# A fused perceiver block on one Trainium2 core: the low parts of the attention probabilities are transposed by two DMA transposes of 512 columns instead of one of 1024

## The chip, the cores and the metric

One core of one Trainium2 chip (trn2) runs the whole block in one launch. The metric is the device time of one execution in microseconds (us). A second figure, the span, runs from the first to the last profiled instruction of the program.

## What is computed

The input x has 2 sequences of 128 tokens with 256 features, the context 2 sequences of 2048 keys with 128 features. Three residual blocks follow each other: a cross attention over the context with 16 query heads in 8 groups, a causal self attention with 16 heads, and a mixture of 8 experts. The change lies in the cross attention alone:

```python
q = (text_hidden @ Wq)...            # 16 heads of 128
k = (vision_tokens @ Wk)...          # 8 groups, each for two heads
scores = jnp.einsum('bhtd,bhsd->bhts', q, k) / scale
attn = jax.nn.softmax(scores, axis=-1)
out = jnp.einsum('bhts,bhsd->bhtd', attn, v)
return out.reshape(...) @ Wo
```

## The kernel before

**Pairs.** The cross attention runs over 16 pairs: one sequence with one group, which is two heads (h = 0, 1). A pair has 2 x 2048 scores for each of the 128 tokens. `each_pair(body)` calls each engine's `body(m)` for m = 0 to 18. In step m TensorE computes the scores of pair m in eight blocks of 512 keys (L1169 to L1171, three matmuls each, since both factors are split into a high and a low part). Between them it sums the probabilities times the context for an earlier pair. This sum is called u (L1197 to L1199, again three matmuls for each of 16 blocks of 128 keys). Block 0 of u of pair p starts at the end of step p + 1, the rest follows in step p + 2. Later steps also carry parts of the self attention, the experts follow after the last pair.

**Quarters.** The scores of a pair are handled in four quarters q of 1024 keys: head q // 2, half q % 2. A quarter goes through this chain:

1. VectorE adds the mask to the scores of 512 keys and keeps the row maximum (L1482).
2. ScalarE takes the exponential of the quarter in place (L1273). Then it writes its rounding to float16, the high part, into `p16[:, q, 0, :]` (`high_p16`, L1280) and counts `p16_hi_ready`.
3. GpSimd subtracts the high part from the exponential and writes the rest, the low part, into `p16[:, q, 1, :]` (`low_p16`, L1050). It does this in two instructions of 512 keys. Only the second counts `p16_lo_ready`.
4. SyncE (SP) issues two DMA transposes, `turn(a, q, 0)` for the high part and `turn(a, q, 1)` for the low part (L962), each of 128 x 1024 float16 values. They write `pT16`, where the keys lie on partitions, as TensorE needs them. Each adds 16 to the semaphore `turned[q]` when it has landed.

`pT16` has two buffers (pairs alternate), `p16` has one. So ScalarE's `high_p16` of a pair waits until both transposes of the quarter before it in this place have landed (`turned[q]`), and the high transpose of pair a waits until TensorE has read pair a - 2.

**SP's queue.** SP takes its instructions in order and waits in order: for each quarter the high transpose, then the low one, 128 in all. Six loads of w_qkv (L967, one ahead of quarters 0 and 2 of pairs 5 to 7) and four of gu (L970, ahead of pairs 10 to 13) stand between them. The queue holds no other work from pair 0 to the end of pair 15. After it stand the experts' weights (L991 and on).

**Who waits for the transposes.** TensorE waits at two places of a pair's u, ahead of block 0 for quarters 0 and 2, and ahead of block 8 for quarters 1 and 3 (L1190 to L1192). ScalarE waits in `high_p16` (L1279). VectorE and GpSimd don't.

Of the kernel before, what the change touches and what calls it, by code (L numbers as in the profile page):

```python
# [13 lines left out]
def perceiver_block(nc, x, ctx, ctxT, mask, Wq, WkT, WvT, Wo, w_qkv, w_out, q_gain, router_wT_, router_b,  # L14
# [3 lines left out]
    ALU, ACT, AX = mybir.AluOpType, mybir.ActivationFunctionType, mybir.AxisListType  # L18
    P = 128
# [6 lines left out]
    KB = KEYS // P  # L26
    PAIRS = B * G
# [19 lines left out]
    with es:  # L47
# [84 lines left out]
        QUARTER = KEYS // 2  # L132
# [12 lines left out]
        pT16 = sb("pT16", [P, 2, 2, KB, 2 * P], f16, r_p())  # L145

        scores = sb("scores", [P, 2, KEYS], f32, r_sm())

        p16 = sb("p16", [P, 4, 2, QUARTER], f16, r_pt())
# [122 lines left out]
        turned = [sem(f"turned{q}") for q in range(4)]  # L272
# [231 lines left out]
        def act_step(act, name, b):  # L504
            def copy_out(wait_for, dst, src, done):
                act.wait_ge(s_(wait_for), b + 1)
                act.activation(dst, src, ACT.Copy).then_inc(s_(done), 1)

            if name == "hT1":
                copy_out("hT1_pe", hT1[b][:, :], bank(A_BANK, DC * P), "hT1_ready")  # L510
            elif name == "sq":
                act.wait_ge(s_("qk_pe"), b + 1)
                act.activation(sq[b][:, :], bank(B_BANK), ACT.Square).then_inc(s_("squares"), 1)
            elif name == "qk":
                act.wait_ge(s_("qk_pe"), b + 1)
                act.activation(qk_c[b][:, :], bank(B_BANK), ACT.Copy).then_inc(s_("qk_copied"), 1)
            elif name == "v":
                act.wait_ge(s_("v_pe"), b + 1)
                act.wait_ge(s_("qkz_clear"), b + 1)
                v_v = bank(A_BANK, D).rearrange("p (n two d) -> p n two d", two=2, d=SD)  # L520
                for odd in range(2):
                    dst = vz[b][:, odd, :].rearrange("p (n two d) -> p n two d", two=2, d=SD)
                    last = act.activation(dst[:, :, odd, :], v_v[:, :, odd, :], ACT.Copy)
                last.then_inc(s_("v_ready"), 1)
            elif name == "qkTa":
                copy_out("qkTa_pe", qkT[b][:, 0:4, :], bank(A_BANK), "qkTa_ready")
            elif name == "qkTb":
                copy_out("qkTb_pe", qkT[b][:, 4:6, :], bank(B_BANK, 2 * P), "qkTb_ready")
            elif name[0] == "S":
                g = int(name[1])  # L530
                act.wait_ge(s_("self_nb"), 4 * b + g + 1)
                for n in range(4 * g, 4 * g + 4):
                    if b == 0:
                        last = act.activation(sm1[b][:, n, :], sm1[b][:, n, :], ACT.Exp, bias=stat_s[b][:, 1, n:n + 1],
                                              accum_out=stat_s[b][:, 2, n:n + 1])
                    else:
                        last = act.activation(sm1[b][:, n, :], sm1[b][:, n, :], ACT.Exp, bias=stat_s[b][:, 1, n:n + 1])  # L537
                last.then_inc(s_("self_exp"), 1)
            elif name[0] == "T":
                g = int(name[1])  # L540
                act.wait_ge(s_("self_pT"), 4 * b + g + 1)
                if g >= 2:

                    act.wait_ge(s_("self_y"), 4 * b + g - 1)
                act.activation(p1T[b][:, g % 2, :, :], bank(T_BANK[b][g]), ACT.Copy).then_inc(s_("pT_copied"), 1)
            elif name == "R":
                act.wait_ge(s_("inv_turned"), b + 1)
                act.activation(rT[b][:, :], bank(R_BANK, D), ACT.Copy).then_inc(s_("inv_copied"), 1)
            elif name == "hT2":
                copy_out("hT2_pe", hT2[b][:, :, :], bank(A_BANK, DC * P), "hT2_ready")  # L550
            elif name == "rank":
                act.wait_ge(s_("gap"), b + 1)
                act.activation(gap[b][:, 1:2], gap[b][:, 0:1], ACT.Exp).then_inc(s_("gap_exp"), 1)
            elif name == "raw":
                n = expert_of(b)
                k, e = n % 2, n % E
                act.wait_ge(s_("gu_pe"), b + 1)
                if n >= 2:

                    act.wait_ge(s_("up_clip"), n - 1)  # L560
                if n == 0:

                    act.wait_ge(p16_lo_ready, 4 * PAIRS)
                for j, dst, done in ((0, gate_r, "gate_raw"), (1, up_r, "up_raw")):
                    for ic in inner_of(b):
                        last = act.activation(dst[:, k, ic * T:(ic + 1) * T], gu_bank(b)[:, (j * IC + ic) * T:(j * IC + ic + 1) * T],  # L566
                                              ACT.Identity, bias=gu_biasT[:, ic, j, e:e + 1])
                    last.then_inc(s_(done), 1)
            elif name == "tanh":
                n = expert_of(b)  # L570
                act.wait_ge(s_("gate_min"), b + 1)
                if n >= 2:

                    act.wait_ge(s_("glu"), n - 1)
                act.activation(tanh_s[:, n % 2, inner_cols(b)], gate_s[:, n % 2, inner_cols(b)], ACT.Tanh, scale=ALPHA / 2)\
                    .then_inc(s_("tanh_ready"), 1)
            elif name == "store":
                store(act, 0)
# [327 lines left out]
        def _(sp):  # L906
# [48 lines left out]

            def turn(a, q, piece):
                h, half = q // 2, q % 2
                sp.wait_ge((p16_hi_ready, p16_lo_ready)[piece], 4 * a + q + 1)
                if a >= 2 and piece == 0:

                    sp.wait_ge(u_ready if half else half_read, a - 1)
                sp.dma_start_transpose(pT16[:, a % 2, piece, half * KB // 2:(half + 1) * KB // 2, h * P:(h + 1) * P],  # L962
                                       p16[:, q, piece, :]).then_inc(turned[q], 16)

            def w_qkv_part(c, n):
                cols = slice(n * D, (n + 1) * D)
# [26 lines left out]
            gu_load(2)  # L993
            down_load(1)
            for q in range(4):
                sp.wait_ge(turned[q], 32 * PAIRS)
            sp.wait_ge(u_ready, PAIRS - 1)
            for e in range(EA, E):
                gu_load(e)
# [5 lines left out]
        def _(pool):  # L1005
# [39 lines left out]
            def low_p16(p, q):  # L1045
                pool.wait_ge(p16_hi_ready, 4 * p + q + 1)

                for n in range(2):
                    keys = slice(n * QUARTER // 2, (n + 1) * QUARTER // 2)
                    last = pool.tensor_tensor(p16[:, q, 1, keys], scores[:, q // 2, q % 2 * QUARTER:(q % 2 + 1) * QUARTER][:, keys],  # L1050
                                              p16[:, q, 0, keys], ALU.subtract)
                last.then_inc(p16_lo_ready, 1)

            for j in range(2):
                split_ctxT(j)
# [32 lines left out]
        def _(pe):  # L1088
# [62 lines left out]
            def body(m):  # L1151
# [5 lines left out]
                for i in range(8):  # L1157
# [26 lines left out]
                    if live(p):  # L1184
                        b = p // G
                        if t == 0:
                            pe.wait_ge(ctx16_lo_ready, 4 * (b + 1))

                            wait_above(pe, proj_added, p - 1)
                        if t % 4 == 0:  # L1190
                            for q in (t // 4, 2 + t // 4):
                                pe.wait_ge(turned[q], 32 * (p + 1))  # L1192
                        u_bank = bank(6 + p % 2, 2 * P)
                        for kb in (2 * t, 2 * t + 1):
                            hi, lo = (pT16[:, p % 2, piece, kb, :] for piece in range(2))
                            ch, cl = ctx16_hi[b][:, kb, :], ctx16_lo[b][:, kb, :]
                            pe.matmul(u_bank, ch, hi, start=(kb == 0), stop=False)  # L1197
                            pe.matmul(u_bank, ch, lo, start=False, stop=False)  # L1198
                            mm = pe.matmul(u_bank, cl, hi, start=False, stop=(kb == KB - 1))  # L1199
                        if t % 4 == 3:  # L1200
                            mm.then_inc(u_ready if t == 7 else half_read, 1)
                    if i == 2 and live(m - 3):
                        p = m - 3
# [24 lines left out]
        def _(act):  # L1228
# [47 lines left out]
            def high_p16(p, q):  # L1276
                act.wait_ge(exps, 4 * p + q + 1)
                if p >= 1:
                    act.wait_ge(turned[q], 32 * p)  # L1279
                act.activation(p16[:, q, 0, :], scores[:, q // 2, q % 2 * QUARTER:(q % 2 + 1) * QUARTER], ACT.Copy).then_inc(p16_hi_ready, 1)  # L1280

            act.wait_ge(prep_pe, prep.index(("hT", 0)) + 1)
# [54 lines left out]
        def _(dve):  # L1337
# [131 lines left out]
            def body(m):  # L1469
                if m == 1:  # L1470
                    dve.wait_ge(small_in, 16 * 5)
                for i in range(8):
                    at = 8 * m + i
                    if live(m):
                        b, h, par = m // G, i // 4, m % 2
                        dve.wait_ge(scores_ready, at + 1)
                        if m >= 1 and i % 2 == 0:

                            dve.wait_ge(p16_lo_ready, 4 * (m - 1) + i // 2 + 1)
                        wait_above(dve, scores_drained, at)  # L1480
                        keys = slice((i % 4) * 512, (i % 4 + 1) * 512)
                        dve.tensor_tensor_reduce(scores[:, h, keys], bank(i % 2), mask_bias[:, b, keys], 1.0,  # L1482
# [127 lines left out]
```

## Time and profile before

| | us |
|---|---|
| median of 3 runs | 305.44 |
| range of these runs | 305.03 to 306.94 |
| the profiled execution's own time | 305.31 |
| its span, first to last instruction | 303.6 |
| TensorE busy in the span | 289.7 |
| VectorE busy | 226.9 |
| ScalarE busy | 219.3 |
| GpSimd busy | 180.4 |

The share of the 16 DMA engines in a stretch counts the time that their packets took. Packets overlap a little, so a full stretch can show a share of somewhat more than 1. The rows of SP are its issues: the time during which SP is taken up by one DMA instruction, not the time of the transfer. Rows of the timeline that follow each other with the same line are merged: start, time from the first start to the last end, and the count behind x.

### The profile page before, as it was taken

The page shows a single profiled execution, that of the slowest core. Times are in us where ns is not written, and L with a number is a line of the kernel's source. Part 1 is how long each engine was busy: PE and PEld are TensorE (multiplying, and loading weights), DVE is VectorE, ACT ScalarE, POOL GpSimd, SP SyncE. Part 2 cuts the span into 40 slices and gives each one's busy share as a digit, 9 for nine tenths or more (in the row PEclk, how much of TensorE's full clock was granted, in tenths as well). Part 3 has the DMA queues.
Part 4 walks back from the last instruction along what each step waited for, and adds up shares of the span by engine and source line. Part 5 has one row for each costly group of instructions (what it writes and reads, how often), then busy time and mean ns, then how long its engine had stood idle before and what let it go on. Part 6 is the DMA issues. An engine that isn't in the chain of part 4 may idle for free.

```text
span 303.6 us, 6009 instructions
## 1 busy us (share of the span) xinstructions
PE 289.7 (95%) x1938; PEld 221.4 (73%) x1938; DVE 226.9 (75%) x718; ACT 219.3 (72%) x415; POOL 180.4 (59%) x192
## 2 busy tenths in 40 slices
PE   7999979999999999989999999999999989899996
PEld 7787757777877777657667677677779868688894
DVE  4567876678899998667698595897687458886676
ACT  1726869997879798796968789699985226756642
POOL 3642586778789998876998899565886013000000
PEclk9999979999999999999999999999999999999999
DMA  7999888989989999999999999976999992000000
GB/s 239 375 422 368 136 156 97 190 160 151 174 154 162 184 169 209 171 207 190 186 182 190 217 185 192 202 131 119 172 171 189 277 379 82 1 2 2 0 17 18
DMA packets 144175, 51.84 MB, mean 171 GB/s; under 512 B 136584, under 2 KB 140176, under 8 KB 143376
## 3 DMA queue, kind: packets, MB, share of 16 engines
q1 hardware_dynamic: 143856, 51.20, 82.0%
q8 instruction: 15, 0.25, 0.3%
q10 hardware_dynamic: 288, 0.26, 0.3%
q14 instruction: 16, 0.13, 0.1%
HBM read 17.63 MB, written 0.26 MB: 59 GB/s over the span
## 4 chain that ended last, share of the span: by engine, by line
PE 71%; DVE 8%; issue 6%; ACT 6%; DMA 5%; POOL 3%; SPq 1%; DVEq 0%; ACTq 0%; POOLq 0%
PE ps L1169 8%; PE ps L1171 8%; PE ps L1170 8%; PE ps L1197 8%; PE ps L1199 7%; PE ps L1198 7%; PE ps L878 6%; PE ps L1122 3%; PE ps L898 3%; PE ps L1148 3%; DMA pT<-p 2%; DMA ctxT_s<-in_ctx_turned_dram 2%; POOL p L1050 2%; DVE scores L1482 2%; ACT sm L537 1%
## 5 line engine op out<-in xcount | busy, mean ns | idle before, releaser
L1050 POOL TENSOR_TENSOR p<-scores,p 128x512 f16<-128x512 f32 x128 | 149.1, 1189 | 49.1 <-ACT p L1280 48.6
L1482 DVE CUSTOM_DVE_ANT_0 scores<-ps,mask_bias,row_max 128x512 f32<-128x512 f32 x96 | 71.7, 747 | 30.4 <-PE ps L1171 27.7
L1197 PE MATMUL ps<-pT,ctx_hi 128*128 128x256 f16 x256 | 70.2, 274 | 2.7 <-DMA pT<-p 2.7
L1199 PE MATMUL ps<-pT,ctx_lo 128*128 128x256 f16 x256 | 69.8, 273 | 0.0
L1198 PE MATMUL ps<-pT,ctx_hi 128*128 128x256 f16 x256 | 69.8, 273 | 0.0
L1280 ACT ACTIVATE p<-scores 128x1024 f16<-128x1024 f32 x64 | 67.5, 1055 | 1.5
L1169 PE MATMUL ps<-ctxT_hi,qs_hi 128*128 128x512 f32 (+1 forms) x128 | 57.6, 450 | 2.6 <-DVE row_max L1482 2.6
L1171 PE MATMUL ps<-ctxT_hi,qs_lo 128*128 128x512 f32 (+1 forms) x128 | 49.8, 389 | 0.0
L1170 PE MATMUL ps<-ctxT_lo,qs_hi 128*128 128x512 f32 (+1 forms) x128 | 49.8, 389 | 0.0
L1273 ACT ACTIVATE scores<-scores,neg_max,q_scale 128x1024 f32<-128x1024 f32 x32 | 39.5, 1234 | 12.0 <-DVE neg_max L1489 11.6
L1197 PEld LDWEIGHTS ps<-pT,ctx_hi 128*128 128x128 f16 x256 | 25.1, 98 | 24.4 <-issue 15.3
L1273 ACT ACTIVATE scores<-scores,neg_max 128x1024 f32<-128x1024 f32 x32 | 36.6, 1143 | 5.6 <-DVE neg_max L1489 5.6
L1198 PEld LDWEIGHTS ps<-pT,ctx_hi 128*128 128x128 f16 x256 | 25.1, 98 | 9.7
L1482 DVE CUSTOM_DVE_ANT_0 scores<-ps,mask_bias 128x512 f32<-128x512 f32 x32 | 22.0, 687 | 10.2 <-PE ps L1171 8.6
L1199 PEld LDWEIGHTS ps<-pT,ctx_lo 128*128 128x128 f16 x256 | 25.0, 98 | 2.9
L1171 PEld LDWEIGHTS ps<-ctxT_hi,qs_lo 128*128 128x128 f32 (+1 forms) x128 | 18.5, 144 | 10.3
L1169 PEld LDWEIGHTS ps<-ctxT_hi,qs_hi 128*128 128x128 f32 (+1 forms) x128 | 18.5, 145 | 7.7 <-DVE row_max L1482 3.0
L1170 PEld LDWEIGHTS ps<-ctxT_lo,qs_hi 128*128 128x128 f32 (+1 forms) x128 | 18.7, 146 | 2.9 <-issue 1.8
L566 ACT ACTIVATE gate_r<-ps,gu_biasT 128x128 f32<-128x128 f32 x32 | 10.0, 362 | 12.5 <-PE ps L878 12.5
L370 POOL TENSOR_TENSOR ln_rs<-ln_ve,minus_half 128x1 f32<-128x1 f32 x6 | 3.4, 571 | 24.9 <-DVE ln_ve L365 24.9
L878 PEld LDWEIGHTS ps<-hT,gu_b 128*128 128x128 f32 x128 | 16.0, 196 | 1.2 <-issue 0.5
L878 PE MATMUL ps<-hT,gu_b 128*128 128x128 f32 x128 | 16.6, 283 | 0.0
(189 smaller groups left out, 506.9 us busy)
## 6 DMA issues: line engine op xcount, KB each, us to landing
wq_s<-in_L_xattn_Wq_dram SPq DMA_DIRECT2D x4, 512.0 KB, 9.8
ctxT_s<-in_ctx_turned_dram SPq DMA_DIRECT2D x2, 1024.0 KB, 10.6
ctx_s<-in_ctx_dram SPq DMA_DIRECT2D x2, 1024.0 KB, 13.1
wo_s<-in_L_xattn_Wo_dram SPq DMA_DIRECT2D x2, 1024.0 KB, 16.3
pT<-p SPq DMA_TRANSPOSE x128, 3.3
gu_b<-_L_ffn_gate_up_proj_dram SPq DMA_DIRECT2D x4, 512.0 KB, 7.1
down_b__123<-in_L_ffn_down_proj_dram SPq DMA_DIRECT2D x6, 256.0 KB, 8.1
gu_a<-_L_ffn_gate_up_proj_dram SPq DMA_DIRECT2D x4, 256.0 KB, 3.2
```

The lines of the kernel that those rows point to most:

```text
L566: last = act.activation(dst[:, k, ic * T:(ic + 1) * T], gu_bank(b)[:, (j * IC + ic) * T:(j * IC + ic + 1) * T], ACT.Identity, bias=gu_bias ...
L878: mm = pe.matmul(gu_bank(b)[:, (j * IC + ic) * T:(j * IC + ic + 1) * T], lhs, hT2[row][:, c, :], start=(c == 0), stop=(c == DC - 1))
L1050: last = pool.tensor_tensor(p16[:, q, 1, keys], scores[:, q // 2, q % 2 * QUARTER:(q % 2 + 1) * QUARTER][:, keys], p16[:, q, 0, keys], ALU ...
L1169: pe.matmul(dst, qh, ch, start=True, stop=False)
L1170: pe.matmul(dst, qh, cl, start=False, stop=False)
L1171: mm = pe.matmul(dst, ql, ch, start=False, stop=True)
L1197: pe.matmul(u_bank, ch, hi, start=(kb == 0), stop=False)
L1198: pe.matmul(u_bank, ch, lo, start=False, stop=False)
L1199: mm = pe.matmul(u_bank, cl, hi, start=False, stop=(kb == KB - 1))
L1273: act.activation(part, part, ACT.Exp, bias=neg_max[:, p % 2, h:h + 1], scale=q_scale[:, p - G:p - G + 1] if p >= G else SCALE, accum_out=r ...
L1280: act.activation(p16[:, q, 0, :], scores[:, q // 2, q % 2 * QUARTER:(q % 2 + 1) * QUARTER], ACT.Copy).then_inc(p16_hi_ready, 1)
L1482: dve.tensor_tensor_reduce(scores[:, h, keys], bank(i % 2), mask_bias[:, b, keys], 1.0, row_max[:, par, i - 1:i] if i % 4 else -MASKED[b], ...
```

## The change

The low part of each quarter is transposed by two DMA transposes of 128 x 512 instead of one of 128 x 1024. GpSimd counts `p16_lo_ready` after each of its two instructions, and each of the two transposes waits for its own half. The high part is transposed as before. All counts that wait for the transposes or for the low parts are adjusted: 48 for each pair in `turned[q]` where it was 32, and 8 for each pair in `p16_lo_ready` where it was 4. VectorE waits, as before, for the whole low quarter before it overwrites the scores.

```diff
             def turn(a, q, piece):
                 h, half = q // 2, q % 2
-                sp.wait_ge((p16_hi_ready, p16_lo_ready)[piece], 4 * a + q + 1)
-                if a >= 2 and piece == 0:
-
-                    sp.wait_ge(u_ready if half else half_read, a - 1)
-                sp.dma_start_transpose(pT16[:, a % 2, piece, half * KB // 2:(half + 1) * KB // 2, h * P:(h + 1) * P],
-                                       p16[:, q, piece, :]).then_inc(turned[q], 16)
+                if piece == 0:
+                    sp.wait_ge(p16_hi_ready, 4 * a + q + 1)
+                    if a >= 2:
+
+                        sp.wait_ge(u_ready if half else half_read, a - 1)
+                    sp.dma_start_transpose(pT16[:, a % 2, 0, half * KB // 2:(half + 1) * KB // 2, h * P:(h + 1) * P],
+                                           p16[:, q, 0, :]).then_inc(turned[q], 16)
+                    return
+
+                for n in range(2):
+                    sp.wait_ge(p16_lo_ready, 8 * a + 2 * q + n + 1)
+                    blocks = slice(half * KB // 2 + n * KB // 4, half * KB // 2 + (n + 1) * KB // 4)
+                    sp.dma_start_transpose(pT16[:, a % 2, 1, blocks, h * P:(h + 1) * P],
+                                           p16[:, q, 1, n * QUARTER // 2:(n + 1) * QUARTER // 2]).then_inc(turned[q], 16)
...
                 for n in range(2):
                     keys = slice(n * QUARTER // 2, (n + 1) * QUARTER // 2)
-                    last = pool.tensor_tensor(p16[:, q, 1, keys], scores[:, q // 2, q % 2 * QUARTER:(q % 2 + 1) * QUARTER][:, keys],
-                                              p16[:, q, 0, keys], ALU.subtract)
-                last.then_inc(p16_lo_ready, 1)
+                    pool.tensor_tensor(p16[:, q, 1, keys], scores[:, q // 2, q % 2 * QUARTER:(q % 2 + 1) * QUARTER][:, keys],
+                                       p16[:, q, 0, keys], ALU.subtract).then_inc(p16_lo_ready, 1)
...
                             for q in (t // 4, 2 + t // 4):
-                                pe.wait_ge(turned[q], 32 * (p + 1))
+                                pe.wait_ge(turned[q], 48 * (p + 1))
...
                 if p >= 1:
-                    act.wait_ge(turned[q], 32 * p)
+                    act.wait_ge(turned[q], 48 * p)
```

The only engine whose order of instructions changes is SP. Before, quarters 0 and 1 of pair 5 stand in SP's queue like this, with the load ahead of them (each row with the semaphores that it waits for; pT is `pT16`, p is `p16`, 8x128 is 8 blocks of 128 keys):

```order
L967 DMA w_qkv_s<-in_L_attn_w_qkv_dram 128x256 [waits wprime_pe]
L962 DMA_TRANSPOSE pT_98<-p_100 128x8x128 [waits half_read,p16_hi_ready]
L962 DMA_TRANSPOSE pT_98<-p_100 128x8x128 [waits p16_lo_ready]
L962 DMA_TRANSPOSE pT_98<-p_100 128x8x128 [waits u_ready,p16_hi_ready]
L962 DMA_TRANSPOSE pT_98<-p_100 128x8x128 [waits p16_lo_ready]
```

In the changed kernel the same place reads:

```order
L975 DMA w_qkv_s<-in_L_attn_w_qkv_dram 128x256 [waits wprime_pe]
L963 DMA_TRANSPOSE pT_98<-p_100 128x8x128 [waits half_read,p16_hi_ready]
L970 DMA_TRANSPOSE pT_98<-p_100 128x4x128 [waits p16_lo_ready] x2
L963 DMA_TRANSPOSE pT_98<-p_100 128x8x128 [waits u_ready,p16_hi_ready]
L970 DMA_TRANSPOSE pT_98<-p_100 128x4x128 [waits p16_lo_ready] x2
```

Each quarter now has three transposes, one of 8 blocks of 128 keys and two of 4, so a pair has twelve where it had eight, and the queue of the whole kernel has 192 where it had 128. The loads between them stand where they stood.

## Rows read from the trace of the kernel before

**Rows 1.** The page's head: span, busy time of each engine
```profile
span 303.6 us, 6009 instructions
PE 289.7 (95%) x1938; PEld 221.4 (73%) x1938; DVE 226.9 (75%) x718; ACT 219.3 (72%) x415; POOL 180.4 (59%) x192
```
**Rows 2.** Stretches: us, busy us of each engine (instructions), TensorE clock, DMA share, GB/s
```profile
135.00:157.00 22.00, 22.00 (x156) 15.18 (x153) 15.37 (x43) 17.65 (x25) 18.21 (x20) 1.00 1.08 188
157.00:211.00 54.00, 52.41 (x394) 36.44 (x393) 41.97 (x154) 46.48 (x92) 41.81 (x47) 1.00 0.98 179
```
**Rows 3.** Timeline of SP's queue, pairs 2 to 9: start, us, line, count
```profile
57.83 39.38 SPq L962 DMA_TRANSPOSE pT<-p  x24
...
97.95 5.83 SPq L962 DMA_TRANSPOSE pT<-p  x4
103.84 0.57 SPq L967 DMA_DIRECT2D w_qkv_s<-in_L_attn_w_qkv_dram  x1
104.50 5.54 SPq L962 DMA_TRANSPOSE pT<-p  x4
...
129.95 27.73 SPq L962 DMA_TRANSPOSE pT<-p  x20
157.72 0.58 SPq L970 DMA_DIRECT2D gu_a<-_L_ffn_gate_up_proj_dram  x1
```
**Rows 4.** The chain of work that ended last, around 130 us
```profile
125.53 2.30 POOL p L1050 x2
127.83 1.40 SPq L962
...
129.95 1.24 SPq L962
131.23 3.41 DMA pT<-p
...
134.77 0.27 PE ps L1197
```
**Rows 5.** Waits of TensorE on the transposes, whole span: us, times, longest
```profile
PE ps L1197 <- DMA pT<-p: 2.7, 3, 1.4
```
**Rows 6.** L962 in 31:46, then in 134:158: issue ns and landing us (min/median/max)
```profile
L962 SPq DMA_TRANSPOSE pT<-p x9: 1231/1232/1336, 30.8 to 45.7; - x9
DMA to landing us min/median/max: 3.0/3.1/4.1
...
L962 SPq DMA_TRANSPOSE pT<-p x17: 1252/1332/1551, 134.0 to 156.3; - x17
DMA to landing us min/median/max: 3.2/3.3/4.9
```
**Rows 7.** Plain loads on the same queue: issue at the start, and between transposes
```profile
1.80 0.42 SPq L911 DMA_DIRECT2D wkT<-in_L_xattn_Wk_dram  x1
...
9.46 0.52 SPq L939 DMA_DIRECT2D router_bb<-n_L_ffn_router_bias_dram  x1
...
L967 SPq DMA_DIRECT2D w_qkv_s<-in_L_attn_w_qkv_dram x6: 570/577/598, 97.3 to 129.3; - x6
```
**Rows 8.** Waits of SP's queue in 57:97: us, times, longest
```profile
SPq L962 <- POOL p L1050: 7.2, 8, 1.2
SPq L962 <- ACT p L1280: 1.1, 1, 1.1
```
**Rows 9.** GpSimd's low parts: duration ns min/median/max
```profile
L1050 POOL TENSOR_TENSOR p<-scores,p x128: 1147/1162/1631, 28.5 to 231.8; 128x512 f16<-128x512 f32 x128
```
**Rows 10.** Timeline of SP's queue, pairs 10 to 15
```profile
170.31 0.58 SPq L970 DMA_DIRECT2D gu_a<-_L_ffn_gate_up_proj_dram  x1
...
182.05 0.58 SPq L970 DMA_DIRECT2D gu_a<-_L_ffn_gate_up_proj_dram  x1
...
194.57 0.58 SPq L970 DMA_DIRECT2D gu_a<-_L_ffn_gate_up_proj_dram  x1
195.24 40.45 SPq L962 DMA_TRANSPOSE pT<-p  x24
```

More of the change, by code:

```diff
@@ L561, in act_step @@
                 if n == 0:
-                    act.wait_ge(p16_lo_ready, 4 * PAIRS)
+                    act.wait_ge(p16_lo_ready, 8 * PAIRS)
                 for j, dst, done in ((0, gate_r, "gate_raw"), (1, up_r, "up_raw")):
@@ L995, in _ @@
             for q in range(4):
-                sp.wait_ge(turned[q], 32 * PAIRS)
+                sp.wait_ge(turned[q], 48 * PAIRS)
             sp.wait_ge(u_ready, PAIRS - 1)
@@ L1477, in body @@
                         if m >= 1 and i % 2 == 0:
-                            dve.wait_ge(p16_lo_ready, 4 * (m - 1) + i // 2 + 1)
+                            dve.wait_ge(p16_lo_ready, 8 * (m - 1) + 2 * (i // 2 + 1))
                         wait_above(dve, scores_drained, at)
```

## The prediction

> **What bounds the kernel now.** I read the page's head first. TensorE is busy for 289.7 of 303.6 us [rows 1], so it looks like the bound and the transposes like covered work. The stretches say more: at 135 to 157 us TensorE is busy throughout, but the DMA engines have a share of 1.08 as well, at 188 GB/s [rows 2]. So two resources are full at once. The timeline of SP's queue tells when. From 129.95 us it issues 20 transposes in 27.73 us, that is 1.387 us for each, with no gap that a source could explain [rows 3]. From pair 5 to pair 9 (97.95 to 157.72 us) it holds 40 transposes and 5 plain loads in 59.77 us, nearly without a pause. Ahead of that it has air: 24 transposes of pairs 2 to 4 take 39.38 us, 1.64 us each, and there SP waits 7.2 us for GpSimd and 1.1 us for ScalarE [rows 3, 8].
>
> The chain of work that ended last shows that the full stretch matters. It goes from GpSimd's two low parts into SP's queue at 127.83 us, through a transpose issued at 129.95 us that lands 4.7 us later, and into u on TensorE at 134.77 us [rows 4]. TensorE loses only 2.7 us to the transposes in the whole span, in three waits [rows 5]. So in pairs 5 to 9 the transposes arrive just in time. What makes SP's queue slower there reaches TensorE at nearly full price, and a TensorE that is 95% busy can't make it up later.
>
> **The change part by part.** GpSimd does the same two instructions, with one count more, which costs nothing on an engine that waits for its sources. TensorE, ScalarE and VectorE wait for other numbers on the same semaphores. What is really new is on SP: 64 transposes of 1024 columns go, 128 of 512 come.
>
> Let h be what one issue of 512 columns takes. The trace has only the 1024-column size: 1.231 us where the queue is not full, 1.332 us in the median where it is [rows 6]. Bounds for h: 0.62 us, if the time is all per column (1.231/2), and 1.23 us, if none of it is. For the fixed part I take plain loads on the same queue, which take 0.42 us at the start and 0.577 us between the transposes [rows 7]: 0.50 us, the middle. They are another kind of DMA, so this is an estimate. It makes h = 0.50 + (1.231 - 0.50)/2 = 0.865 us. Between two issues lie 0.06 us (27.73/20 = 1.387, less 1.332).
>
> Now per quarter, high and low part together. Before: 2 x 1.387 = 2.77 us. After: the high part 1.23 + 0.06 = 1.29, as the DMA engines are no longer what holds it back, and the low part 2 x (0.865 + 0.06) = 1.85, so 3.14 us. That is 0.37 more for each quarter in the full stretch, 1.5 us a pair.
>
> - Pairs 0 to 4: covered. 12 quarters of pairs 2 to 4 need 12 x 3.14 = 37.7 us and had 39.38 [rows 3]. The first half is also ready 1.16 us before the second [rows 9], so its issue falls into time in which SP waited for GpSimd [rows 8]. Cost 0; if this cover were gone, 12 x 0.37 = 4.4 us.
> - Pairs 5 to 9: 20 quarters x 3.14 = 62.8, plus 5 loads at 0.66 us (103.84 to 104.50, rows 3) = 3.3, so 66.1 us where it was 59.77: +6.3. Against it stands what the queue gains ahead by issuing the first halves early, at most one issue, 0.865 us; I take 0.8. Net +5.5.
> - Pairs 10 to 12: the queue takes 157.72 to 194.57, 36.85 us for three pairs [rows 3, 10]. After: 3 x (12.56 + 0.66) = 39.7, +2.8 us. Here TensorE sets the pace (busy for 52.41 of 54 us, DMA share 0.98) [rows 2] and doesn't wait for transposes, so part of this is hidden. Bounds 0 and 2.8; I take two thirds, 1.9, because one of these pairs (170.31 to 182.05, 11.74 us) is much shorter than the 13.2 us that it would need, so that a lead of a transpose or so is soon used up.
> - Pairs 13 to 15: 12 x 3.14 = 37.7 us fit into 40.45 [rows 10]. Cost 0.
> - The weights behind the queue (L991 and on) are issued later by the same amount as the rest: no cost of their own.
>
> What queues behind the added issues: the high transpose of the next quarter, and through `turned[q]` ScalarE's `high_p16` one pair later, then GpSimd and the next low part. That loop carries the delay on, but adds none while SP is the slowest in it.
>
> Sum: 5.5 + 1.9 = 7.4 us on the profiled execution's own time of 305.3 (its span of 303.6 and 1.7 around it), so 312.7; the median of the runs shown is 0.1 above that execution, which gives 312.8.
>
> A page that speaks against the change: the Trainium skill, "DMA: Bandwidth & Descriptors", section "Rules for kernel authors", says to join many small transfers into a large one, and that under 64 KB one pays mostly overhead. A half here is 128 KB. The rule names no price for a transpose, so the sum doesn't draw on it; the direction agrees with 0.42 us for a plain load's issue.
>
> The rows give the transposes 188 GB/s with the DMA engines full [rows 2]. The same page, section "Latency and other measured facts", has 261 GB/s for DMA transposes with a non-contiguous middle dimension. By the page the engines would have a quarter of their time free, and the slot of 1.387 us would be SP's issue alone; the cost per quarter would then start from 2 x 1.29 = 2.58 us and not 2.77, which makes it 0.56 us and the sum 3.8 us larger over pairs 5 to 9, 316.6 us, still inside the forecast's own range below. The measured slot decides, and I stay with 2.77.
>
> **The rivals.**
>
> *Not slower: a half costs half.* The place is SP's queue in pairs 5 to 9, the price is that of the fixed part alone. Two halves fit into the slot that they replace when 2 x (h + 0.06) is at most 2.77 - 1.29 = 1.48, so from h of 0.68 us down (fixed part 0.13 us); with 0.8 us in hand from the early first halves it is still next to nothing at 0.2 us. For it: the DMA engines are full there, and part of the 1.33 us may be SP held back by them. Against it: the issue takes 1.23 us also where the queue is idle and the engines free [rows 6], so it isn't back-pressure, and a plain load has a fixed cost of 0.42 us at least. Time: 305.4 to 306.
>
> *A half costs nearly a whole.* If most of the 1.23 us is fixed, h = 1.0 makes a quarter 3.41 us: pairs 5 to 9 +11.7, pairs 10 to 12 +6.1, the rest +1, less 0.8: 323. With h = 1.23 a quarter takes 3.87 us, a pair 15.5 us, SP's queue bounds the attention from pair 2 on, and the terms are 21 + 11.5 + 6 for pairs 5 to 15 and 7 for pairs 2 to 4, less 0.8: about 350. For it: the tiny load of the router's bias (`router_bb`) took 0.52 us to issue where that of half of the weights wkT took 0.42 [rows 7], so there the issue doesn't shrink with the data. Against it: the transposes take 0.8 us longer to issue than plain loads, and something that grows with the data must fill that.
>
> *Faster: the waits of TensorE go.* The first half lands a step earlier, and the three waits, 2.7 us in all [rows 5], go: 302.7 us at best, 0.9% faster. Against it: at these three places SP is behind its sources, so no early half helps. The edit does nothing at all wherever the queue is full, since both halves are ready before SP comes to them.
>
> **How the numbers follow.** A measurement of this kernel can tell about 1% from no change, 3 us. The forecast, a fixed part between 0.35 and 0.6 us, gets 0.58. Its own range by the same sum: at 0.35 a quarter takes 2.99 us, +2.5 and +0.7 us, 308.6; at 0.6 it takes 3.24 us, +7.5 and +3 to 4 us, 316 to 317. A half at half price gets 0.19, with times up to 308.4. Nearly a whole (317 to 350) gets 0.20, most of it at the low end. Faster by over 1% gets 0.03: it needs more than the 2.7 us of waits. The range leaves out about 1 in 10 at each end: 305.5 to 325. So slower by over 1% gets 0.78, within 1% 0.19, faster 0.03. The likeliest case sits at 312.8.
>
> **What would show it.** In the profile after, the issues of the halves should take 0.8 to 0.95 us each and the whole ones 1.23 to 1.28. The queue should need about 66 us for pairs 5 to 9, DMA share there should fall below 1, and TensorE's waits on pT should grow from 2.7 to some 10 us, nearly all from pair 5 on. Pairs 0 to 4 should end when they did. Halves of 0.65 us would make the first rival right; halves of 1.1 us and more, and waits already in pairs 2 to 4, the second. If the halves take 0.87 us and the time still is 305, then the lead between landing and use was larger than I read from the chain.

## The result and the profile after

The changed kernel takes 370.04 us (median of 4 runs, 369.69 to 370.4) where the kernel before took 305.24 in the same comparison: 1.213 times as long, 95% interval 1.209 to 1.217. I had forecast 312.8 us, with a range up to 325. The direction was right, the size was not: it is 64.8 us more, where the forecast had 7.4.

The page's head and the digits of the DMA engines (tenths of their full share, in 40 slices of the span) after the change, and below them the same digits before:

```profile
span 368.4 us, 6073 instructions
## 1 busy us (share of the span) xinstructions
PE 307.1 (83%) x1938; PEld 228.1 (62%) x1938; DVE 225.5 (61%) x718; ACT 219.7 (60%) x415; POOL 180.2 (49%) x192
...
DMA  7999677696676776867777777777687769400000
```

```profile
DMA  7999888989989999999999999976999992000000
```

Nobody has more work, apart from TensorE's busy time, which I come to below. The span is 64.8 us longer and every engine's share falls, that of the DMA engines too. At 135 to 157 us they were full before (1.08, rows 2). After:

```profile
97.00:157.00 60.00, 47.90 (x286) 33.30 (x283) 38.45 (x101) 34.97 (x51) 35.87 (x34) 0.89 0.72 131
157.00:211.00 54.00, 41.44 (x245) 26.50 (x244) 25.83 (x79) 31.55 (x44) 32.10 (x32) 0.87 0.73 133
```

The columns are those of rows 2. The DMA share is 0.72, and TensorE is busy for 48 of 60 us. When all compute engines and the transfers are partly idle, look at who issues. These are SP's rows, first at the start of the cross attention and at the start of pair 2 (61.40 us), then for the loads ahead of pairs 5 and 10 and behind pair 15:

```profile
28.25 1.33 SPq L963 DMA_TRANSPOSE pT<-p  x1
...
40.45 1.31 SPq L963 DMA_TRANSPOSE pT<-p  x1
41.80 2.58 SPq L970 DMA_TRANSPOSE pT<-p  x2
44.43 1.31 SPq L963 DMA_TRANSPOSE pT<-p  x1
45.78 2.58 SPq L970 DMA_TRANSPOSE pT<-p  x2
48.40 2.28 SPq L963 DMA_TRANSPOSE pT<-p  x1
...
61.40 1.24 SPq L963 DMA_TRANSPOSE pT<-p  x1
...
111.45 0.58 SPq L975 DMA_DIRECT2D w_qkv_s<-in_L_attn_w_qkv_dram  x1
...
197.12 0.58 SPq L978 DMA_DIRECT2D gu_a<-_L_ffn_gate_up_proj_dram  x1
...
300.41 0.46 SPq L999 DMA_DIRECT2D down_b<-_ffn_down_proj_bias_dram  x1
```

Two halves (L970) take 2.58 us of SP, a whole one 1.31. From the first quarter of pair 0 on the queue has no gap of 0.5 us or more. It ends at 300.41 us where it ended at 235.80 before (195.24 + 40.45, rows 10, and the load behind it): 64.6 us later, and the span is 64.8 us longer. What comes behind the queue's end takes 68.0 us, where it took 67.8. The whole loss is in this queue.

SP is not held up by its sources. GpSimd's row, SP's last half and a line of the profile's list of SP's waits, all after the change, and SP's row before:

```profile
L1058 POOL TENSOR_TENSOR p<-scores,p x128: 1148/1159/1614, 28.3 to 286.9; 128x512 f16<-128x512 f32 x128
299.03 1.26 SPq L970 DMA_TRANSPOSE pT<-p  x1
SPq L970 <- POOL p L1058: 53.6, 67, 2.0
...
L962 SPq DMA_TRANSPOSE pT<-p x128: 1231/1284/2702, 28.4 to 234.3; - x128
```

GpSimd starts its last low part at 286.9 us and needs 1.16 us for it; SP issues the transpose of it at 299.03 us, 11 us after it was ready. Before, the last ones stand at 231.8 [rows 9] and 234.3 us. The 53.6 us of waiting for GpSimd in the third line are not real. Who ended a wait is inferred from the last event of a semaphore, and for an SP that is behind its sources this event belongs to a later quarter. There is no room for such waits: 192 issues of about 1.27 us (244), ten loads (7), what lies between (about 12) and a few long issues, on which more below (9), fill the 272.2 us from 28.25 to 300.41.

The view of the halves' line says why the queue is longer:

```profile
L970 SPq DMA_TRANSPOSE pT<-p x128: 1189/1272/2596, 29.6 to 299.0; - x128
...
  PE ps L1204: 50.8, 16
  ACT p L1287: 26.4, 21
...
DMA to landing us min/median/max: 2.5/2.5/4.5
```

A half has 512 columns and its issue takes 1.189 us at least, 1.272 in the median, where 1024 columns took 1.231 and up to 1.33 [rows 6]. It lands sooner, 2.5 us after its issue and not 3.0 to 3.3, so the transfer did get shorter. The issue hardly did. TensorE waits 50.8 us for transposes, in 16 waits, where it waited 2.7 [rows 5], and ScalarE 26.4 us for the place in `p16`, where it didn't wait before.

### The profile page after: what moved, and what is told of

It is laid out like the page before. It is cut to its first block, busy times and chain, and to the rows that moved or that the text cites. A ratio compares the mean times of both kernels' runs of the same rounds, so it can differ in the third digit from the quotient of the medians.

```text
span 368.4 us, 6073 instructions
## 1 busy us (share of the span) xinstructions
PE 307.1 (83%) x1938; PEld 228.1 (62%) x1938; DVE 225.5 (61%) x718; ACT 219.7 (60%) x415; POOL 180.2 (49%) x192
## 4 chain that ended last, share of the span: by engine, by line
PE 42%; POOL 14%; DMA 13%; ACT 11%; issue 10%; DVE 5%; SPq 4%; POOLq 0%; ACTq 0%; DVEq 0%
POOL p L1058 12%; DMA pT<-p 11%; ACT p L1287 5%; PE ps L1204 5%; PE ps L1205 4%; PE ps L1206 4%; PE ps L878 4%; PE ps L1176 4%; PE ps L1178 4%; PE ps L1177 4%; PE ps L1129 2%; PE ps L898 2%; SPq L970 2%; DMA ctxT_s<-in_ctx_turned_dram 2%; ACT scores L1280 2%
## 5 line engine op out<-in xcount | busy, mean ns | idle before, releaser
L1204 PE MATMUL ps<-pT,ctx_hi 128*128 128x256 f16 x256 | 75.3, 294 | 50.8 <-DMA pT<-p 50.8
L1287 ACT ACTIVATE p<-scores 128x1024 f16<-128x1024 f32 x64 | 67.5, 1055 | 27.4 <-DMA pT<-p 26.4
L1204 PEld LDWEIGHTS ps<-pT,ctx_hi 128*128 128x128 f16 x256 | 26.7, 104 | 78.7 <-issue 69.9
L1205 PE MATMUL ps<-pT,ctx_hi 128*128 128x256 f16 x256 | 75.0, 293 | 0.0
L1206 PE MATMUL ps<-pT,ctx_lo 128*128 128x256 f16 x256 | 74.8, 292 | 0.0
L1176 PE MATMUL ps<-ctxT_hi,qs_hi 128*128 128x512 f32 (+1 forms) x128 | 60.2, 470 | 1.6 <-DVE row_max L1489 1.6
L1177 PE MATMUL ps<-ctxT_lo,qs_hi 128*128 128x512 f32 (+1 forms) x128 | 52.2, 408 | 0.0
L1178 PE MATMUL ps<-ctxT_hi,qs_lo 128*128 128x512 f32 (+1 forms) x128 | 52.1, 407 | 0.0
L1280 ACT ACTIVATE scores<-scores,neg_max,q_scale 128x1024 f32<-128x1024 f32 x32 | 39.4, 1232 | 18.0 <-DVE neg_max L1496 17.9
L1205 PEld LDWEIGHTS ps<-pT,ctx_hi 128*128 128x128 f16 x256 | 26.7, 104 | 11.2 <-issue 1.8
L1206 PEld LDWEIGHTS ps<-pT,ctx_lo 128*128 128x128 f16 x256 | 26.9, 105 | 4.8
L1176 PEld LDWEIGHTS ps<-ctxT_hi,qs_hi 128*128 128x128 f32 (+1 forms) x128 | 19.4, 152 | 6.5 <-DVE row_max L1489 2.7
L1471 DVE SCALAR_TENSOR_TENSOR att_acc<-ps,head_inv,att_acc 128x256 f32<-128x256 f32 x30 | 14.3, 480 | 5.8 <-PE ps L1220 5.8
L1329 ACT ACTIVATE u_hi<-ps,ctx_down 128x256 fp32r<-128x256 f32 x16 | 7.3, 459 | 15.6 <-PE ps L1206 15.6
```

Source lines behind the costliest of these rows:

```text
L1176: pe.matmul(dst, qh, ch, start=True, stop=False)
L1177: pe.matmul(dst, qh, cl, start=False, stop=False)
L1178: mm = pe.matmul(dst, ql, ch, start=False, stop=True)
L1280: act.activation(part, part, ACT.Exp, bias=neg_max[:, p % 2, h:h + 1], scale=q_scale[:, p - G:p - G + 1] if p >= G else SCALE, accum_out=r ...
L1471: last = dve.scalar_tensor_tensor(out=att_acc[:, b, h, :], in0=src, scalar=head_inv[:, par, h:h + 1], in1=att_acc[:, b, h, :], op0=ALU.mul ...
```

## The experiments

After the result I held **theory A**: each transpose occupies SP for about 1.25 us whatever its size, and the queue is then the bound. Its rivals: the added counts and waits cost something (B), the early first half gives back a part (C), the issue is flat only up to 1024 columns (D). Each ratio is to the kernel before on the same chip. The diffs of e1 to e6 are shortened: in the code of these runs a function `parts(a, piece)` returns the number of transposes of a part (piece 0 is the high part, 1 the low one), and for the changed kernel it would return `1 + piece`.

**e1: the counts alone.** GpSimd counts each half, SP issues one transpose of 1024 for the low part, after the second count:

```diff
-                for n in range(2):
-                    sp.wait_ge(p16_lo_ready, 8 * a + 2 * q + n + 1)
+                sp.wait_ge(p16_lo_ready, 8 * a + 2 * q + 2)
...
-                    sp.dma_start_transpose(pT16[:, a % 2, 1, blocks, h * P:(h + 1) * P],
-                                           p16[:, q, 1, n * QUARTER // 2:(n + 1) * QUARTER // 2]).then_inc(turned[q], 16)
+                sp.dma_start_transpose(pT16[:, a % 2, 1, half * KB // 2:(half + 1) * KB // 2, h * P:(h + 1) * P],
+                                       p16[:, q, 1, :]).then_inc(turned[q], 16)
```

> GpSimd counts each half, but SP issues one transpose of 1024 columns per low part, after the second count. Theory A (each transpose takes SP about 1.25 us to issue, whatever its size, and the queue of SP is then the bound): 128 transposes as before, so 305 us, within 1. Theory B (part of the loss comes from the added counts and waits on GpSimd and SP): above 308 us.

Measured: 304.63 us, ratio 0.999 (0.996 to 1.003). The added counts cost nothing that can be measured, and theory B falls.

**e2: the high part split instead.** The high part in two transposes of 512, the low one whole:

```diff
-            return 1 + piece
+            return 2 if piece == 0 else 1
```

> The high part is turned in two transposes of 512 columns, the low part in one of 1024. Theory A: again 192 issues of about 1.27 us, the queue full from pair 1 on, so 370 us, within 4, and issues of 1.25 us for all three. Theory B (the loss hangs on the low parts: on their waits for GpSimd or on their short transfers at the end of a quarter): clearly below, 305 to 345 us.

Measured: 370.71 us, ratio 1.212 (1.205 to 1.218), issues of 1.267 us in the median. It doesn't matter which part is split or who made it, only how many transposes there are.

**e3: both halves late.** The changed kernel, but both halves wait for the second count:

```diff
-                    sp.wait_ge(p16_lo_ready, 8 * a + 2 * q + n + 1)
+                    sp.wait_ge(p16_lo_ready, 8 * a + 2 * q + 2)
```

> The low part in two transposes of 512 as in the changed kernel, but both wait for GpSimd's second half. Theory A: SP is up to 10 us behind its sources from pair 2 on, so the early wait is worth nothing: 370 us, within 2. Theory C (the early first half gives back a part of the loss): 373 us or more.

Measured: 370.72 us, ratio 1.213 (1.204 to 1.222), against 1.213 for the changed kernel. What the change is built on, the earlier start of the first half, is worth nothing that can be measured here (the interval is 3 us to either side), since SP comes to both halves when they have long been ready. Theory C, which wanted 373 us or more, falls.

**e6: the low part in four transposes of 256 columns** (one run alone):

```diff
-            return 1 + piece
+            return 1 + 3 * piece
```

> The low part in four transposes of 256 columns, so five issues per quarter, 320 in all. Theory A: each issue 1.2 to 1.3 us again, 6.8 us per quarter, 530 to 545 us. Rival (below some size the issue shrinks with the data, so that four of 256 take SP what two of 512 take): 370 to 450 us, issues of 0.7 us.

Measured: 529.84 us, 224 more than before for 192 transposes more, 1.17 us each.

**e8: one transpose of 2048 columns per quarter.** `pT16` is laid out by half, part and block, so that both parts of a quarter are 16 blocks in a row:

```diff
-        pT16 = sb("pT16", [P, 2, 2, KB, 2 * P], f16, r_p())
+        pT16 = sb("pT16", [P, 2, 2, 2 * (KB // 2), 2 * P], f16, r_p())
...
+                if piece == 0:
+                    return
+                sp.wait_ge(p16_lo_ready, 4 * a + q + 1)
...
+                sp.dma_start_transpose(pT16[:, a % 2, half, :, h * P:(h + 1) * P],
+                                       p16[:, q, :, :].rearrange("p piece keys -> p (piece keys)")).then_inc(turned[q], 16)
```

> One transpose of 2048 columns per quarter, high and low part together, issued when the low part is there: 64 issues. Theory A: the issue takes about 1.25 us again, SP is busy for a third of the time, and the DMA engines are what is left, with about 2.6 us per quarter: 302 to 306 us. Theory D (the issue is flat up to 1024 columns only and grows above, because it waits for the transfer): the issue takes about 2.5 us, and the time is 303 to 308 us.

Measured: 305.3 us, ratio 1.002 (0.998 to 1.006). The transposes of e6 and e8 by tile, each row as in rows 6 (e6 has high parts of 1024 and low parts of 256 in one row):

```profile
L973 SPq DMA_TRANSPOSE pT<-p x320: 1168/1244/2703, 28.5 to 460.8; - x160
...
DMA to landing us min/median/max: 2.3/2.4/5.2
```

```profile
L963 SPq DMA_TRANSPOSE pT<-p x64: 1317/2000/3397, 30.8 to 234.7; - x64
...
DMA to landing us min/median/max: 4.2/4.5/6.7
```

The smallest issues are 1.168 us at 256 columns, 1.189 at 512, 1.231 at 1024 [rows 6] and 1.317 at 2048. They lie on a line, 0.021 us for the first 256 columns more, 0.042 for the next 512, 0.086 for the next 1024. So the smallest issue costs 1.15 us and 0.084 us for each 1024 columns: at 1024 columns 93% of it is fixed. Up to 1024 columns it isn't the DMA engines that make it long. In e6 they are idle for most of the time, and its median is 1.244 us all the same (columns of rows 2, share 0.39):

```profile
97.00:157.00 60.00, 28.81 (x166) 21.27 (x167) 21.52 (x66) 22.10 (x33) 23.06 (x22) 0.73 0.39 76
```

At 2048 columns the smallest issue is not the usual one, the median is 2.0 us. Full engines are a part of it: at 135 to 157 us, with a share of 1.04, the median is 2.7 us. They aren't all of it, as the only issue at 179 to 181 us shows, with a share of 0.44:

```profile
135.00:157.00 22.00, 21.39 (x151) 14.95 (x152) 14.54 (x42) 17.25 (x23) 17.77 (x19) 1.00 1.04 189
L963 SPq DMA_TRANSPOSE pT<-p x9: 1792/2697/3397, 132.7 to 155.1; - x9
...
179.00:181.00 2.00, 2.00 (x16) 1.37 (x14) 1.90 (x8) 1.08 (x1) 2.00 (x2) 1.00 0.44 85
L963 SPq DMA_TRANSPOSE pT<-p x1: 1951/1951/1951, 179.0 to 179.0; - x1
```

So theory D is right above 1024 columns: there an issue mostly takes 1.8 us and more, also where the engines have time. What SP waits for in it stays open. For the halves it doesn't matter, since from 256 to 1024 columns the issue is nearly flat.

**e11: the low part split by rows**, 64 tokens with 1024 columns each (one run alone):

```diff
+                    rows = slice(n * P // k, (n + 1) * P // k)
+                    sp.dma_start_transpose(pT16[:, a % 2, piece, blocks, h * P + n * P // k:h * P + (n + 1) * P // k],
+                                           p16[rows, q, piece, :]).then_inc(turned[q], 16)
```

> The low part in two transposes of 64 rows (tokens) and 1024 columns instead of 128 rows and 512 columns, both after the second half. Same bytes. Theory A (the 1.15 us are fixed per transpose): issues of 1.2 us, 365 to 372 us. Rival (the fixed part follows the number of rows, not of columns): issues of 0.6 to 0.7 us, 305 to 315 us.

Measured: 372.36 us, issues of 1.193 us at least and 1.272 in the median, high parts included. The fixed part doesn't follow the rows either.

**e4 and e5: where an added transpose costs.** The low parts are split in some pairs alone (`parts` returns `1 + piece if a < 3 else 1`, and `1 + piece if 5 <= a < 10 else 1`):

> The low parts are split in pairs 0 to 2 alone: 12 transposes more, 15.7 us of issue where the queue before waited for its sources. Theory A: mostly covered, 306 to 310 us. Rival (an added issue costs its 1.3 us wherever it stands): 321 us.

> The low parts are split in pairs 5 to 9 alone: 20 transposes more, 26 us of issue where the queue was already full. Theory A: nearly the whole price less 2 to 3 us: 326 to 331 us. Rival (the loss comes from the loop over ScalarE and GpSimd, not from the queue): well below, under 320 us.

Measured: e4 310.31 us, ratio 1.016 (1.014 to 1.019); e5 329.62, ratio 1.079 (1.074 to 1.083). 12 transposes more in pairs 0 to 2 cost 4.8 us (310.31 less 305.49), 0.40 us each, just above the 306 to 310 us expected and far from the rival's 321; 20 more in pairs 5 to 9 cost 24.1 us, 1.2 us each. The queue of e5 shows the place. The load ahead of pair 10 stood at 157.72 us [rows 3]:

```profile
183.52 0.58 SPq L981 DMA_DIRECT2D gu_a<-_L_ffn_gate_up_proj_dram  x1
...
259.77 0.48 SPq L1002 DMA_DIRECT2D down_b<-_ffn_down_proj_bias_dram  x1
```

25.8 us are lost by then. Up to the queue's end 1.8 of them come back (259.77 against 235.80 us).

**e7 and e12: another load on the same queue.** The kernel of e1, which takes the time of the kernel before, with a plain copy of one word a partition behind the transposes of each quarter (e7), or of quarters 1 and 3 alone (e12). Nobody reads what they write:

```diff
                     for piece in range(2):
                         turn(a, q, piece)
+                    sp.dma_start(extra[:, 4 * a + q, :], minus_half[:, :]).then_inc(extra_in, 16)
```

> The kernel before with a plain copy of one word a partition behind each quarter's transposes, 64 in all, into a tile that nobody reads; the output does not change. Its issue takes about 0.58 us and 0.1 between. It tests the queue arithmetic at about half the price of a transpose. Theory A: 0.6 to 0.7 us more per quarter in SP's queue, 317 to 324 us. Rival (a plain copy behind transposes costs next to nothing, as the queue has that much time left): 305 to 308 us.

> The plain copy of e7 behind quarters 1 and 3 alone, 32 in all, which puts 0.65 us on every second quarter, 0.33 us per quarter: about the price (0.37) that my prediction gave the change. It tests the rest of the prediction's arithmetic, the cover and the stages, apart from its wrong price. If cover and stages were right: 0.33/0.37 of 7.4, so 6 to 9 us more, 311 to 314 us. Rival (the cover was read too large, as e7 with 334 us may say): 316 us or more.

Measured: e7 334.21 us, ratio 1.093 (1.087 to 1.098), above the 317 to 324 us that I expected; e12 316.0 us, ratio 1.034 (1.027 to 1.040), not the 311 to 314 expected but at the rival's mark. The two tell of the rest of my arithmetic, apart from the price of a transpose. In e12 (the profiled execution took 318.0 us, the slowest of four) the loads ahead of pairs 5, 10 and 13 are followed by the first transpose of these pairs, and the queue ends before the bias load:

```profile
99.05 2.69 SPq L975 DMA_TRANSPOSE pT<-p  x2
...
166.78 1.24 SPq L975 DMA_TRANSPOSE pT<-p  x1
...
207.20 6.46 SPq L975 DMA_TRANSPOSE pT<-p  x4
...
247.67 0.48 SPq L1008 DMA_DIRECT2D down_b<-_ffn_down_proj_bias_dram  x1
```

Against 97.95, 158.40, 195.24 and 235.80 before, the queue is late by 1.1, 8.4, 12.0 and 11.9 us. So pairs 0 to 4 cost 1.1 us, pairs 5 to 9 cost 7.3, pairs 10 to 12 cost 3.6, and the last three nothing. Each copy takes about 0.65 us, so ten of them in pairs 5 to 9 are 6.5 us and six in pairs 10 to 12 are 3.9: in both stretches the full price reached the path. e7 says the same at twice the price:

```profile
101.41 2.65 SPq L975 DMA_TRANSPOSE pT<-p  x2
...
176.14 2.62 SPq L975 DMA_TRANSPOSE pT<-p  x2
...
220.58 3.37 SPq L975 DMA_TRANSPOSE pT<-p  x2
...
263.88 0.47 SPq L1007 DMA_DIRECT2D down_b<-_ffn_down_proj_bias_dram  x1
```

The same four places are late by 3.5, 17.7, 25.3 and 28.1 us. Twenty copies (13 us) cost 14.2 in pairs 5 to 9, twelve (7.8) cost 7.6 in pairs 10 to 12, and even pairs 0 to 4 and 13 to 15 let 3.5 and 2.8 through.

**e9 and e10: a version that might beat both.** Joined transposes of 2048 columns only in pairs 5 to 11 (`joined(a)` is `5 <= a < 12`), or in pairs 5 to 15 (`a >= 5`), and two of 1024 elsewhere:

> One transpose of 2048 columns per quarter in pairs 5 to 11 alone, where the queue of the kernel before was full and ahead of it the sources had long been ready; two of 1024 elsewhere, as before. Theory A (the full stretch is held up by SP and the DMA engines at 2.77 us a quarter, and joined transposes need 2.6): TensorE's 2.7 us of waits for the transposes shrink, 303.0 to 305.0 us. Rival (TensorE's own work is the bound there as well): 305 to 306 us, no difference.

> The same with the joined transposes in pairs 5 to 15. Theory A: 302.5 to 305.0 us. Rival: the last quarters land 1.2 us later after their source, since one transfer of 2048 takes 4.25 us to land where one of 1024 takes 3.1, so 305.5 to 307 us.

Measured: e9 304.68 us, ratio 0.998 (0.997 to 1.000); e10 304.92, ratio 1.001 (0.999 to 1.004). Both lie where theory A put them, but the waits that it wanted shorter didn't shrink: TensorE waits 3.0 and 3.5 us for transposes, and 2.7 before. No version beats the kernel before by more than can be measured. In e9 at 97 to 157 us TensorE and the DMA engines are both still full, with fewer issues on SP:

```profile
97.00:157.00 60.00, 56.98 (x389) 40.17 (x388) 47.36 (x131) 49.70 (x71) 51.17 (x49) 1.00 1.05 187
```

## Why the prediction was wrong, point by point

**What bounds the kernel before: right.** SP's queue and the DMA engines are full in pairs 5 to 9. e5 shows that work put on the queue there arrives at nearly full price, e4 that a third of the price is paid where SP waits for its sources.

**The price of a half, h: this step failed.** I took the fixed part of an issue from plain loads on the same queue (0.42 to 0.58 us, rows 7), chose 0.50 and let the rest of the 1.231 us shrink with the columns: h = 0.865 us. Measured are 1.189 at least and 1.272 in the median. The fixed part is 1.15 us, twice the whole issue of a plain load between transposes, and the term was mis-sized by 0.4 us on each of 128 issues. What misled me was the argument that something which grows with the data must fill the 0.8 us between a plain load and a transpose. It was an argument, with no row behind it: the trace before had one size of transpose alone, and two numbers of another kind of DMA don't measure a slope. The upper bound of 1.23 us was in the text, with 350 us as its time, but with a weight too small, and cut out of the range. The text held that the 1.23 us aren't back-pressure, as the engines were free where [rows 6] start. They weren't, their share at 31 to 46 us is 0.82; the conclusion holds, but it takes e6 to show it.

**The upper end was also too low.** With h = 1.23 I gave about 350 us, and it was 370. I put 3.87 us on a quarter. Over the whole attention it is (300.41 - 28.25 - 10 loads x 0.67)/64 = 4.15 us. A usual quarter takes 3.98 us from start to start (40.45 to 44.43 above). The rest are eleven issues of 1.5 us and more, such as the one at 48.40 us, together 9 us over the usual; before there were eight, with 5.6 us. What SP waits for in them stays open. The 20 us between 350 and 370 are then 56 x 0.28 = 15.7 for pairs 2 to 15, 3.6 that were lost already in pairs 0 and 1, for which I had nothing (pair 2 starts at 61.40 us and not at 57.83), and the 0.8 taken off for the early halves. (In the sum for h = 1.0 the rest is 2 us and not 1, which changes nothing here.)

**The stages.** Against rows 3 and 10 the queue after is late by 14.2 us at the start of pair 5 (112.13 us, behind the load shown above), 39.4 at pair 10, and 64.6 at its end. I had 0 for pairs 0 to 4. That was right for my price (12 quarters x 3.14 us fit into 39.38) and wrong for the true one: at 4 us a quarter the queue is the bound from pair 0 on, no cover is left, and pairs 13 to 15 have none either.

**The two deductions: wrong as well, but small.** I took off 0.8 us for the early first halves and a third of the price in pairs 10 to 12. e3 shows that the early halves are worth nothing, e12 that pairs 10 to 12 paid in full (3.6 of 3.9 us), and that pairs 0 to 4 let 1.1 us through. Without a term for early halves, which e12 doesn't have, the arithmetic at 0.33 us a quarter gives 6.6 us for pairs 5 to 9 and two thirds of 2.3 for pairs 10 to 12, 8.1 us in all, and e12 measured 11.1, with an interval of 2 us to either side. So at that price these steps were about 3 us off. Of the 57 us between forecast and result, 37 are the price of the issue, the cover that it uses up and pairs 10 to 12 paid in full (312.8 to 350), and 20 are those that the upper end lacked.

**What the text named as a sign.** I wrote that halves of 1.1 us and more, and waits already in pairs 2 to 4, would make the second rival right. The halves take 1.27 us, and TensorE waits before pair 5 reaches the queue at 112 us:

```profile
74.79 0.27 PE L1204 MATMUL ps<-pT,ctx_hi 128*128 128x256 f16 x1 [2.63 <-DMA pT<-p]
...
91.36 0.37 PE L1204 MATMUL ps<-pT,ctx_hi 128*128 128x256 f16 x1 [3.59 <-DMA pT<-p]
```

The DMA share fell below 1, as forecast, but for a stronger reason.

**TensorE's longer busy time is a consequence.** It is busy for 307.1 us and not 289.7 with the same 1938 instructions. The granted clock is 0.89 and 0.87 in the two stretches shown, a mix of its two levels of 2.4 and 1.2 GHz, where it was 1.00, the upper level alone, before [rows 2]. The engine has its gaps in these stretches, of up to 5.4 us at a time, and it is within them that the clock falls: the gap of 4.2 us that ends at 108.78 us is followed by the lower level.

```profile
108.00:111.00 3.00, 2.22 (x9) 1.62 (x9) 0.00 (x0) 2.28 (x3) 1.74 (x3) 0.50 0.72 135
```

The queue's end alone accounts for 64.6 of 64.8 us, so the clock adds nothing to the path. That follows from the sums; I ran no kernel for it.

**The rules named from the Trainium skill.** The Trainium skill, "DMA: Bandwidth & Descriptors", section "Issuing engines are not separate DMA queues", says that the time a sequencer needs to initiate a DMA is usually small relative to the DMA. Here a half's issue takes 1.27 us and it lands 2.5 us after the issue's start, so that half of the time is the issue, and it is this "usually" that fails: with one queue and small transposes, the issue is the bound. The rule of the same page of the Trainium skill to join small transfers, which the prediction named and put no price on, had the direction right. Joining beyond 1024 columns gains nothing in e8, where 64 issues of 2.0 us in the median took the place of 128 of 1.28 and the engines were full at 135 to 157 us.

## What to carry to other kernels

Before you cut a DMA in two to start the first part sooner, add up the issues on the queue that carries it: number of DMAs times the issue time in the timeline, against the time that the stretch has. For a transpose of up to 1024 columns take the issue as fixed; beyond that, measure it. An earlier start helps only where the queue waits for its source; where it is behind, both parts are ready and only the added issue is left. And where one price decides and the trace has only its bounds, keep the bound in the range.

## What the runs showed of the hardware

- The issue of a DMA transpose on SP (float16) took at least 1.168, 1.189, 1.231 and 1.317 us at 256, 512, 1024 and 2048 columns of 128 rows, and 1.193 us at 64 rows of 1024. Up to 1024 columns it is nearly fixed, where a plain copy on the same queue took 0.58 us.
- At 2048 columns an issue mostly takes longer than its least: 1.951 us with the DMA engines at a share of 0.44, and 2.7 us in the median with a share of 1.04 (e8).
- The landing, counted from the start of the issue, grows with the size: 2.3, 2.5, 3.0 and 4.2 us at least.
- A queue with one transpose of 1024 and two of 512 columns for each quarter, 4 us in all, leaves the 16 DMA engines at a share of 0.72: one SP can't keep them full with these.
